# A second level of quarter products for one of seven products in coupled pairs, with the operand scaling moved from VectorE to ScalarE

**Profile.** How to read it: one execution, slowest core, us unless ns; L and a number is a source line. 1 busy time by engine, 2 the same in 40 slices (tenths; PEclk the granted TensorE clock), 3 DMA queues, 4 the chain that set the end, 5 groups by cost and what they waited for, 6 DMA issues and landing times.

```text
span 834.9 us, 13745 instructions
## 1 busy us (share of the span) xinstructions
PE 807.9 (97%) x4753; PEld 419.9 (50%) x4756; DVE 696.9 (83%) x1004; ACT 448.7 (54%) x610; POOL 243.4 (29%) x233
## 2 busy tenths in 40 slices
PE   2999999989999999999999999999999999999997
PEld 1444474635555555555555555555555555555553
DVE  6999887998888888888888888888888888888885
ACT  3989658974444444444444444444444444444440
POOL 3777571002222222222222222222222222222220
PEclk9999999999999999999999999999999999999999
DMA  9999930002222222222222222222222323322212
GB/s 347 420 420 421 427 133 1 2 26 103 102 102 101 102 102 101 101 101 101 101 101 101 102 101 101 101 101 101 101 101 101 101 101 101 101 101 101 102 51 100
DMA packets 29090, 110.38 MB, mean 132 GB/s; under 512 B 2920, under 2 KB 3056, under 8 KB 28016
## 3 DMA queue, kind: packets, MB, share of 16 engines
q1 hardware_dynamic: 28896, 109.66, 35.4%
q10 hardware_dynamic: 144, 0.00, 0.0%
HBM read 76.09 MB, written 33.56 MB: 131 GB/s over the span
## 4 chain that ended last, share of the span: by engine, by line
PE 82%; DVE 11%; ACT 3%; issue 1%; DMA 1%; SPq 0%; POOL 0%; DVEq 0%; ACTq 0%; POOLq 0%
PE ps L1273 69%; DVE halves L783 4%; DVE halves L775 4%; PE ps L1248 3%; PE ps L1250 3%; PE ps L1249 3%; PE ps L1196 1%; PE ps L1131 1%; DMA x_most<-in_x_dram 1%; ACT edges_t L654 1%; DVE mean_var L785 1%; ACT weights L642 1%; ACT x_most L529 1%; PE ps L1216 1%; ACT adj_t L635 0%
## 5 line engine op out<-in xcount | busy, mean ns | idle before, releaser
L1273 PE MATMUL ps<-right,left 128*128 128x512 f16 x2688 | 591.0, 379 | 3.2 <-ACT u L629 1.4
L1273 PEld LDWEIGHTS ps<-right,left 128*128 128x128 f16 x2688 | 260.0, 98 | 307.3 <-ACT u L629 2.3
L499 POOL TENSOR_TENSOR h_lo<-h,h_hi 128x1024 f16<-128x1024 f32 x62 | 165.6, 2670 | 514.0 <-ACT h_hi L571 514.0
L611 ACT CAST left<-z 128x512 f16<-128x512 f32 x217 | 125.8, 616 | 185.1 <-DVE z L988 104.8
L1010 DVE TENSOR_TENSOR left<-z,left 128x512 f16<-128x512 f32 x217 | 143.3, 683 | 20.9 <-ACT left L611 20.9
L1035 DVE SCALAR_TENSOR_TENSOR result<-result,bias_sb,x 128x1024 f32<-128x1024 f32 (+1 forms) x65 | 138.0, 2124 | 0.1
L567 ACT ACTIVATE h<-x,norms 128x1024 f32<-128x1024 f32 x62 | 76.9, 1240 | 97.7 <-POOL h_lo L499 97.7
L1248 PE MATMUL ps<-w_hi,h_hi 128*128 128x128 f16 x496 | 86.3, 219 | 0.0
L1249 PE MATMUL ps<-w_lo,h_hi 128*128 128x128 f16 x496 | 86.3, 219 | 0.0
L1250 PE MATMUL ps<-w_hi,h_lo 128*128 128x128 f16 x496 | 86.3, 219 | 0.0
L1131 PE MATMUL ps<-x_most,ident 128*128 128x512 f32 x166 | 74.0, 606 | 12.3 <-ACT x_most L529 12.3
(11 more groups left out here) (152 smaller groups left out, 602.6 us busy)
## 6 DMA issues: line engine op xcount, KB each, us to landing
x<-in_x_dram SPq DMA_DIRECT2D x64, 512.0 KB, 4.1
out_dram<-result SPq DMA_DIRECT2D x63, 512.0 KB, 2.9
x_most<-in_x_dram SPq DMA_DIRECT2D x27, 1024.0 KB, 17.8
x_most<-in_L_gnn_gumbel_dram SPq DMA_DIRECT2D x8, 1024.0 KB, 21.0
x_end<-in_x_dram SPq DMA_DIRECT2D x4, 1024.0 KB, 19.0
x_most<-in_x_dram SPq DMA_DIRECT2D x2, 256.0 KB, 3.2
x_most<-in_x_dram SPq DMA_DIRECT2D x1, 512.0 KB, 4.2
dinv_row<-dinv_dram SPq DMA_DIRECT2D x1, 512.0 KB, 3.5
```

The source lines that it names most:

```text
L499: pool.tensor_tensor(h_lo[:, parity], h[:], h_hi[:, parity], ALU.subtract).then_inc(h_lo_ready, 1)
L611: act.copy(left[:, parity, k, 0], z[:, of]).then_inc(left_hi_ready, 1)
L1273: mm = pe.matmul(bank(BANK[k]), left[:, parity, k, left_part, i * P:i * P + P], right[:, right_half, i, RIGHT[k]], start=(k in OPENS and n ...
```

**Timings so far.**

| | us |
|---|---|
| median of 3 runs (lowest, highest) | 837.03 (836.8, 837.25) |
| the profiled execution, and its span | 836.71, span 834.9 |
| TensorE matmuls busy | 807.9 (97%) |
| VectorE busy | 696.9 (83%) |
| ScalarE busy | 448.7 (54%) |
| GpSimd busy | 243.4 (29%) |
| mean of one: ScalarE left operand 128x512 (line 611) | 0.616 |
| mean of one: ScalarE h (567), h_hi (571) | 1.240, 1.046 |
| mean of one: ScalarE copy out of PSUM 128x512 (617, 623, 629) | 0.579 to 0.585 |
| mean of one: VectorE tensor_tensor 128x512 (1010, 1025) | 0.683 |
| mean of one: VectorE projection scaling 128x1024 (973) | 1.217 |

**Reference program.**

```python
N, B, T = 1024, 64, 128
h = relu(layernorm(x, axis=-1))                  # x: (64, 128, 1024)
# gnn: nodes are the 1024 columns
adj   = (sim + gumbel0 > 1 - sim + gumbel1)      # from similarities of the averaged h
nmask = clip(adj + adj.T + eye, 0, 1)
common = nmask @ nmask.T
W  = adj * where(valid, common / max(common) * common, 0)
Wn = dinv[:, None] * W * dinv[None, :]           # 1024 x 1024
xw  = einsum('nbt,to->nbo', h_transposed, weight)
out = einsum('sd,sbt->dbt', Wn, xw) + bias       # the large product, for each of 64 batches
x + transpose(out)
```

**Patch.** Pairs 2 to 31 are taken as 15 couples of an even and an odd pair. The product P2 (A12 by B21) of the two pairs of a couple is one 256-row by 512 product, and it is computed by seven quarter products Q1 to Q7 of 128x256 by 256x256 blocks instead of twice twelve 512-column matmuls: Q1 and Q2 in the even pair, Q6, Q7, Q5, Q4, Q3 in the odd one. Each is 6 matmuls of 256 columns. VectorE forms their sums and adds their results; ScalarE and VectorE make high and low parts of the sums. The quarter results take half of the PSUM space that held the even projection, so both projections of a pair now use the same PSUM banks. The scaling of the projections (scale_y) moves from one VectorE instruction of 1024 columns to eight ScalarE instructions of 128 columns. x is loaded eight batches ahead instead of six, the results have three buffers instead of two, and the loops of ScalarE, VectorE, GpSimd and SyncE are unrolled. The core of the diff:

```diff
+COUPLED = (P1, P7, P6, P5, P3, P4)
+Q1, Q2, Q3, Q4, Q5, Q6, Q7 = range(7)
+Q_ORDER = (Q1, Q2, Q6, Q7, Q5, Q4, Q3)
+QS1, QS2, QS3, QS4, QA22 = range(5)
+QT1, QT2, QT3, QT4 = range(4)
+FIRST_COUPLED = 2
+A12_ODD = 8
+ADDS = 5
...
-        def y_bank(e):
-
-            return ps[:, 3 - e]
+        def y_bank(b):
+            return ps[:, 2 if b == 3 else 3]
+        F_BANK = ps[:, 2, 0:H]
+        BANK_2 = ps[:, 2, H:N]
+        ACROSS = (slice(0, W4), slice(W4, H))
+        def c11_bank(p):
+            return BANK_2 if odd_of_couple(p) else bank(BANK_B)
         UNITS = 2 * S
...
-            def seed_b(p, order=STEADY):
-                act.wait_ge(product_done, done_count(p, P1, order))
-                if not isinstance(p, int) or p >= 1:
-                    act.wait_ge(c11_ready, p)
-                act.copy(bank(BANK_B), bank(BANK_A)).then_inc(b_seeded, 1)
...
+            def scale_y(b):
+                p = b // 2
+                act.wait_ge(y_done, b + 1)
+                if b % 2:
+                    act.wait_ge(left_lo_ready, left_count(p - 1, P4, LO_ORDER))
+                else:
+                    act.wait_ge(s_ready, 4 * p)
+                for c in range(S):
+                    of = ((A11, a12_place(p)), (A21, A22))[b % 2][c // KS]
+                    mul = act.activation(z[:, of, c % KS * P:c % KS * P + P], y_bank(b)[:, c * P:c * P + P],
+                                         ACT.Copy, scale=dinv_y[:, c:c + 1])
+                mul.then_inc(y_ready, 1)
+            def high_next(p, kinds):
                 for k in kinds:
-                    high_left(p + 1, k, parity)
...
+            for p in range(1, PAIRS - 1):
+                high_fixed(2 * p + 2)
+                keep_u1(p)
+                high_fixed(2 * p + 3)
+                keep_u2(p)
+                scale_y(2 * p + 2)
+                high_left(p + 1, P1)
+                if even_of_couple(p):
+                    high_a22(p + 1)
+                else:
+                    high_left(p + 1, P2)
+                keep_u4(p)
+                scale_y(2 * p + 3)
+                if even_of_couple(p):
+                    high_sums(p + 1)
+                high_next(p, HI_ORDER[2:])
+            keep_u1(PAIRS - 1)
...
-            def scale_y(b, e):
-                dve.wait_ge(y_done, b + 1)
-                of = z[:, A11:A12 + 1:A12 - A11] if e == 0 else z[:, A21:A22 + 1]
-                dve.tensor_tensor(of.rearrange("p e (c n) -> p e c n", n=P),
-                                  y_bank(e).rearrange("p (e c n) -> p e c n", c=KS, n=P),
-                                  dinv_rows.rearrange("p (e c) n -> p e c n", c=KS), ALU.mult).then_inc(y_ready, 1)
...
+            def add_quarters(p):
+                first, second = (z[:, a12_place(p - 1), w] for w in ACROSS)
+                other, last = (z[:, a12_place(p), w] for w in ACROSS)
+                n = 4 * couple(p)
+                dve.wait_ge(y_ready, (p - 2) * 2 + 1)
+                dve.wait_ge(sums_hi_ready, couple(p))
+                dve.tensor_tensor(z_q[:, QS1], other, last, ALU.add).then_inc(quarter_sums_ready, 1)
+                dve.tensor_tensor(z_q[:, QS3], first, other, ALU.subtract).then_inc(quarter_sums_ready, 1)
+                dve.wait_ge(quarter_sums_ready, n + 1)
+                dve.tensor_tensor(z_q[:, QS2], z_q[:, QS1], first, ALU.subtract).then_inc(quarter_sums_ready, 1)
+                dve.wait_ge(quarter_sums_ready, n + 3)
+                dve.tensor_tensor(z_q[:, QS4], second, z_q[:, QS2], ALU.subtract).then_inc(quarter_sums_ready, 1)
+            def low_sums(p):
+                dve.wait_ge(sums_hi_ready, couple(p) + 1)
+                dve.wait_ge(quarter_sums_ready, 4 * couple(p) + 4)
+                dve.tensor_tensor(left_q[:, 1, 0:4], z_q[:], left_q[:, 0, 0:4], ALU.subtract).then_inc(sums_lo_ready, 1)
...
+            def add_q1(p):
+                dve.wait_ge(q_done, q_count(p, Q1))
+                dve.wait_ge(u1_kept, p + 1)
+                left_, _ = ACROSS
+                dve.tensor_tensor(bank(BANK_B)[:, left_], u1[:, 0, left_], F_BANK[:, left_], ALU.add).then_inc(q_added, 1)
+            def add_q6_q7(p):
+                dve.wait_ge(q_done, q_count(p, Q7))
+                dve.wait_ge(u1_kept, p + 1)
+                left_, right_ = ACROSS
+                dve.tensor_tensor(u1_more[:], u1[:, 1], F_BANK, ALU.add).then_inc(q_added, 1)
+                dve.wait_ge(q_added, ADDS * couple(p) + 2)
+                dve.tensor_tensor(BANK_2[:, left_], u1_more[:, left_], F_BANK[:, right_], ALU.add).then_inc(q_added, 1)
+            def add_q5(p):
+                dve.wait_ge(q_done, q_count(p, Q5))
+                left_, right_ = ACROSS
+                dve.tensor_tensor(bank(BANK_B)[:, right_], u1[:, 0, right_], F_BANK[:, left_],
+                                  ALU.add).then_inc(q_added, 1)
+                dve.tensor_tensor(BANK_2[:, right_], u1_more[:, right_], F_BANK[:, left_], ALU.add).then_inc(q_added, 1)
...
+            def even_pair(p):
+                add_q1(p)
+                seed_e(p)
+                low_left(p + 1, P1)
+                add_quarters(p + 1)
+                sum_c22(p)
+                low_a22(p + 1)
+                low_sums(p + 1)
+                first_free(p)
+                scale_c(p, P3, BANK_A, first_slot(p), 1, c12_ready)
+                add_left(p + 1, S3)
+                add_left(p + 1, S1)
+                add_left(p + 1, S2)
+                add_left(p + 1, S4)
+                low_left(p + 1, P7)
+                low_left(p + 1, P6)
+                scale_c(p, P4, BANK_E, 2, 0, c21_ready)
+                low_left(p + 1, P5)
+                low_left(p + 1, P3)
+                low_left(p + 1, P4)
+                add_x(1, p)
+            def odd_pair(p):
+                add_q6_q7(p)
+                seed_e(p)
+                add_q5(p)
+                low_left(p + 1, P1)
+                low_left(p + 1, P2)
+                sum_c22(p)
+                add_left(p + 1, S3)
+                add_left(p + 1, S1)
+                add_left(p + 1, S2)
+                add_left(p + 1, S4)
+                first_free(p)
+                scale_c(p, P3, BANK_A, first_slot(p), 1, c12_ready)
+                scale_c11(p - 1)
+                scale_c11(p)
+                low_left(p + 1, P7)
+                add_x(0, p - 1)
+                add_x(0, p)
+                low_left(p + 1, P6)
+                scale_c(p, P4, BANK_E, 2, 0, c21_ready)
+                low_left(p + 1, P5)
+                low_left(p + 1, P3)
+                low_left(p + 1, P4)
+                add_x(1, p)
...
-                    pe.wait_ge(z_next_ready, next_blocks((A12, A22)[e]))
-                elif b > 5:
-                    pe.wait_ge(y_ready, b - 5)
+                if b == 4:
+                    pe.wait_ge(z_next_ready, next_blocks(A12))
+                elif b > 4:
+                    pe.wait_ge(y_ready, b - 4)
                 for s in nodes:
                     node = slice(s * P, s * P + P)
-                    out_ = y_bank(e)[:, place_of(s) * P:place_of(s) * P + P]
+                    out_ = y_bank(b)[:, place_of(s) * P:place_of(s) * P + P]
                     pe.matmul(out_, h_hi[:, e, node], w_hi[:], start=True, stop=False)
                     pe.matmul(out_, h_hi[:, e, node], w_lo[:], start=False, stop=False)
                     mm = pe.matmul(out_, h_lo[:, e, node], w_hi[:], start=False, stop=True)
...
+            def quarter_product(p, q):
+                out_ = {Q1: F_BANK[:, ACROSS[0]], Q2: bank(BANK_B)[:, ACROSS[0]], Q3: bank(BANK_B)[:, ACROSS[1]],
+                        Q4: BANK_2[:, ACROSS[0]], Q5: F_BANK[:, ACROSS[0]], Q6: F_BANK[:, ACROSS[0]],
+                        Q7: F_BANK[:, ACROSS[1]]}[q]
+                hi, lo = ((left_hi_ready, left_count(p, P2, HI_ORDER)), (left_lo_ready, left_count(p, P2, LO_ORDER))) \
+                    if q in (Q1, Q2) else ((a22_hi_ready, couple(p) + 1), (a22_lo_ready, couple(p) + 1)) if q == Q4 else \
+                    ((sums_hi_ready, couple(p) + 1), (sums_lo_ready, couple(p) + 1))
+                for n, (left_part, right_half) in enumerate((high_high, high_low, low_high)):
+                    if n == 0:
+                        pe.wait_ge(*hi)
+                        if q in (Q4, Q5, Q6, Q7):
+                            pe.wait_ge(right_q_ready, 4)
+                    elif left_part:
+                        pe.wait_ge(*lo)
+                    for i in range(2):
+                        mm = pe.matmul(out_, left_quarter(p, q, left_part)[:, i * P:i * P + P], right_of(q, right_half, i),
+                                       start=(q == Q1 and n == 0 and i == 0), stop=(n == 2 and i == 1),
+                                       skip_group_check=True)
+                mm.then_inc(q_done, 1)
...
+            def even_pair(p):
+                run(p, P1)
+                if p > FIRST_COUPLED:
+                    pe.wait_ge(q_added, ADDS * couple(p))
```

(205 more changed lines are left out.)

289 lines of the change are left out of this document (157 added, 132 removed).

**After the run.** Slower: a run takes 5.0% more time than it did.

The changed kernel takes 879.3 us (median of 5 runs, 876.54 to 879.92) against 837.05 us before (5 runs), a ratio of 1.0496 with a 95% interval of 1.0479 to 1.0513. It is slower by 42 us. The forecast had 856 us within 829 to 882: the sign was right, the size less than half of what came.

A forecast was written before the change was run, and what follows sets the result against it. The prediction took TensorE to bound the pair loop, with VectorE's order and ScalarE's longer chain becoming the limit after the change. It summed 837 + 17 (net waits) + 2 (tail) to about 856 us, range 829 to 882.

The forecast's parts named there:

- the quarter products save 0.65 us in a couple: TensorE, pair loop: 42 matmuls of 256 columns replace 24 of 512, 4.54 against 5.18 us; 9.7 us saved over 15 couples.
- Q2 waits for add_q1: Odd pair: VectorE does three additions of x and both C11 before add_q1, so Q2 waits 0 to 2.6 us.
- the sum: Pair loop: 1.8 us of new waits less 0.65 us gained, net 1.15 us a couple, 17 us over 15 couples.
- ScalarE's chain: Even pair's odd projection to odd pair's P5: scalings, sums and operands take 16.7 to 18 us against TensorE's 16.2 us.
- the moved scaling relieves VectorE: Pair loop: moving the scaling to ScalarE relieves VectorE, but VectorE's order and ScalarE's longer chain become the limit; no separate size.
- the tail costs 2 us more: Kernel's end: one more addition and scaling of C11 on VectorE, about 2 us.
- strongest way to the other side: Pair loop: additions and h_lo do not meet, waits fit the slack, only TensorE's saving less the tail counts: 830 us; faster 0.24.

**Why the prediction was right in its sign and wrong in its size.**

**The main cause of the measured outcome.** In each couple TensorE waits about 2 us, ahead of quarter product Q2, for a small addition (add_q1) that stands at the end of VectorE's in-order list. VectorE is late because one of its additions and one of its low parts stand still beside GpSimd's h_lo, and in 10 of 15 couples TensorE's clock falls to half for some 3 us behind the wait. The wait comes to about 25 us net of what the quarter products save, the clock to 17 us. With add_q1 moved forward in VectorE's list and all other work kept, the kernel took 833.0 us; with Q2 moved behind P5 in TensorE's list, 828.2 us; with h_lo cut to 128 columns, which shortens waits of ScalarE too, 828.9 us; the changed kernel itself 879.3 us and the one before 837.0 us.

**Step: the quarter products save 0.65 us in a couple, 9.7 us in all. Right, to about a tenth.** With Q2 moved a couple takes 41.0 us against 41.6 us before, and the whole kernel is 8.7 us faster than before. Six matmuls of 256 columns take 0.66 us, about a quarter of the 2.59 us of twelve of 512 columns.

**Step: Q2 waits for add_q1, which stands behind three additions of x. Right in mechanism, low in size.** The forecast gave 0 to 2.6 us and put 1.8 us of waiting, of all kinds, into the sum. The wait is there in all 15 couples, 1.95 us in the steady ones and 2.5 us in the first; a couple at the full clock takes 1.67 us more than before, where 1.15 us was forecast. That is 25 us instead of 17. The wait lay in the upper half of the forecast's own span, since in every couple but the first an addition and a low part met h_lo: the pair of additions that takes 2.5 us alone took 4.37 us, and three low parts that take 1.9 us took 3.81 us. The forecast had counted no low part as slowed.

**What the sum did not hold: the clock.** This is the step that failed. The forecast counted a wait of TensorE at its own length, and put what follows it at nothing without a reason. The profile after has a granted clock of 0.50 for 3 us right behind the wait in 10 couples, and a couple that has it takes 44.94 us against 43.27 us without. 1.68 us times 10 is 17 us, the larger part of the 23 us by which the forecast fell short; most of the rest is the 8 us by which it had the waits too small. The Trainium skill, "TensorE: Matmul & The Clock Gate", section "Terms", puts the penalty at the time spent throttled times the share of pulses left out; the trace agrees: an 8.1 us window around Q2 of such a couple has a mean clock of 0.79, and 0.21 of 8.1 us is 1.7 us.

**Step: from the odd projection of the even pair to P5 of the odd pair ScalarE's chain takes 16.7 to 18 us, where TensorE has 16.2 us of work. Wrong in effect.** The forecast's own terms add to 16.6 and 17.7 us. The chain took 16.3 us (from the end of the projection at 494.1 us to the end of the copy of u2 at 510.44 us), since h_lo went first and it was the addition that stood still, not h_lo (2.13 us). TensorE lost 0.1 us or less there. With add_q1 moved forward, and so the wait ahead of Q2 removed, TensorE ran at 41.15 us a couple with the very same ScalarE list, and all its waits but the first couple's were gone. The conclusion that ScalarE's longer chain becomes a limit is refuted, though the chain leaves next to no slack.

**Step: the moved scaling relieves VectorE. Right, but not to be seen as long as the wait is there.** With the scaling back on VectorE the kernel took 877.8 us with the wait, and 861.7 us without it (Q2 moved as well), against 879.3 and 828.2 us with the scaling on ScalarE. That the first pair is so close is luck: with the scaling on VectorE the wait was 2.38 us instead of 1.95 us, which cost 0.31 us in a couple, but the clock fell in 7 couples instead of 10. VectorE was not short of time in the changed kernel, it was in the wrong order. Without the wait it has 41.0 us for 36.3 us of work, and 4.9 us more leave it none to spare: a couple then took 43.3 us, with VectorE idle for 2.7 us of them. Alone in the kernel before, the move of the scaling cost 6 us, nearly all of it at four turns of ScalarE's loop.

**Step: the tail costs 2 us more. Too high.** It cost about 0.6 us: VectorE's last instruction ends 2.2 us after TensorE's last matmul in the kernel after (873.1 to 875.3 us) and 1.6 us in the kernel before (830.8 to 832.4 us).

**The forecast's strongest way to the other side: additions and h_lo do not meet, 830 us. Borne out as a mechanism.** With h_lo cut to 128 columns the kernel took 828.9 us (one run).

**What to carry to other kernels.**

When work is taken off the engine that sets the time, look for the new semaphores it waits on, and find where the instruction that releases each one stands in its engine's in-order list: a small instruction behind a few long ones can cost more than the whole saving, and moving it, or moving the waiting work, cost nothing here. Price a new wait of TensorE with what it may do to the clock behind it, here 1.7 us on top of 2 us in 10 couples of 15. And judge a relief of an engine only once the wait is gone: the same move was worth nothing to be seen with the wait and 33 us without it.

**What the runs showed of the hardware.**

- A wait of 1.95 us ahead of Q2 was followed by a granted clock of half in 9 of the last 14 couples and by none in the other 5, with the same instructions and the same length of wait. With the scaling on VectorE, waits of 2.2 to 2.4 us were followed by half the clock in 7 couples of 15. With the scaling on VectorE and Q2 late, a wait of 1.75 us at a projection in each couple left the mean clock at 0.999, and the single wait of 2.51 us in the run with add_q1 moved was followed by Q2 at the full clock. So the length of the wait alone does not decide it. What does is not shown here.
- VectorE and GpSimd can stand still for each other for about a whole instruction: a scalar_tensor_tensor of 1024 columns takes 1.28 us alone and 3.15 us when it starts just behind h_lo (2.13 us), and h_lo takes 3.24 us instead of 2.13 us when it starts beside low parts already running (the kernel before, 461.63 us). Not every instruction of VectorE is held: the sum into bank E (0.70 us) and the scaling of 1024 columns (1.22 us), which both read PSUM, ran at their usual times beside an h_lo of 2.13 us (446.68 to 448.81 us). The Trainium skill, "SBUF — State Buffer", section "SBUF: two separate sides", calls the shared port pair an exclusive lock: whichever starts first has it for its whole instruction, and the other fully blocks. The trace agrees with that: 1.87 us longer for the addition beside an h_lo of 2.13 us.
- With the scaling in ScalarE's list of the kernel before, ScalarE stood for about 2 us at four turns of its loop, on nothing that the profile shows. In the kernel before itself the same loop turns without a gap, so a turn alone does not cost this; what does is open.
- 42 matmuls of 256 columns ran at half the pitch of 512-column ones (0.109 and 0.216 us).
